# Graph attention on 4,096 nodes: another order of the degree-sorted tiles, the first group's h2 stored by SyncE, layer 1's indices carried in the gathered rows

**Profile.** The page is one execution under the profiler, slowest core; times in us unless marked ns, Lnnn a source line. Parts: engine busy times, 40 slices in busy tenths (PEclk is TensorE's granted clock), DMA queues, the critical chain, the costliest instruction groups (busy, mean ns, idle before and its releaser), DMA issues. The chain is left out here.

```text
span 967.3 us, 8291 instructions
## 1 busy us (share of the span) xinstructions
PE 619.0 (64%) x2112; PEld 336.9 (35%) x2112; DVE 590.7 (61%) x1575; ACT 284.8 (29%) x590; POOL 581.7 (60%) x571
## 2 busy tenths in 40 slices
PE   3888884777611334899266878794409668286763
PEld 3544442444311332555143445441204223032321
DVE  4589998899958155898437787775133444324331
ACT  4566552556300011335023425344011111101110
POOL 7888830140671477776547777714663777777772
PEclk9998896979855766999597889998659898788887
DMA  9999999899976519775537777614542666556662
GB/s 305 296 350 347 345 365 394 300 332 371 313 210 122 119 38 312 206 210 158 165 94 207 203 206 205 207 44 163 166 116 84 187 202 188 157 158 191 183 184 95
DMA packets 97381, 205.59 MB, mean 213 GB/s; under 512 B 23736, under 2 KB 25525, under 8 KB 97330
## 3 DMA queue, kind: packets, MB, share of 16 engines
q0 software_dynamic: 39008, 110.48, 39.2%
q1 hardware_dynamic: 53714, 85.89, 26.6%
q10 hardware_dynamic: 4608, 8.65, 2.5%
HBM read 183.90 MB, written 28.37 MB: 219 GB/s over the span
## 5 line engine op out<-in xcount | busy, mean ns | idle before, releaser
L1001 POOL DMA_INDIRECT arena<-table,idx_all x188 | 188.2, 1001 | 108.4 <-issue 56.0
L1373 PE MATMUL bank<-arena 128*128 128x512 f32 x312 | 164.0, 685 | 92.2 <-DMA arena<-table,idx_all 65.9
L1043 POOL DMA_INDIRECT arena<-table,idx_all x156 | 157.4, 1009 | 59.7 <-issue 43.3
L1454 DVE FIND_INDEX8 arena<-ones,arena 128x8 uint32<-128x520 f32 x256 | 177.4, 694 | 0.0
L1257 PE MATMUL bank<-arena 128*128 128x512 f32 x256 | 137.2, 685 | 32.1 <-ACT arena L1080 32.1
L1298 PE MATMUL bank<-ident,arena 128*128 128x128 f32 x752 | 94.1, 285 | 66.5 <-DVE arena L1567 66.5
L1373 PEld LDWEIGHTS bank<-arena 128*128 128x128 f32 x312 | 67.0, 222 | 189.1 <-issue 149.0
L1298 PEld LDWEIGHTS bank<-ident,arena 128*128 128x128 f32 x752 | 88.5, 148 | 86.2 <-DVE arena L1567 79.5
L961 POOL DMA_INDIRECT pair_adj<-in_adj_dram,pair_idx x80 | 102.0, 1275 | 25.4 <-issue 24.5
L1748 DVE TENSOR_TENSOR bank<-bank,x_all 128x512 f32<-128x512 f32 x32 | 22.3, 697 | 140.4 <-PE bank L1373 140.3
L1567 DVE TENSOR_TENSOR arena<-arena,bank 128x2048 f32<-128x2048 f32 (+8 forms) x32 | 105.2, 3287 | 1.1
(11 more groups left out here) (212 smaller groups left out, 831.1 us busy)
## 6 DMA issues: line engine op xcount, KB each, us to landing
arena<-in_adj_dram SPq DMA_DIRECT2D x31, 2048.0 KB, 15.7
table<-arena ACTq DMA_DIRECT2D x32, 264.0 KB
x_all<-in_x_dram SPq DMA_DIRECT2D x32, 256.0 KB, 12.4
arena<-table,idx_all POOLq DMA_INDIRECT x344, 3.7
arena<-in_adj_dram SPq DMA_DIRECT2D x2, 1024.0 KB, 6.8
score_dram<-zeros SPq DMA_DIRECT2D x8, 256.0 KB, 5.7
score_in<-score_dram SPq DMA_DIRECT2D x8, 256.0 KB, 3.4
pair_adj<-in_adj_dram,pair_idx POOLq DMA_INDIRECT x80, 6.3
```

Source lines behind the costliest of these rows:

```text
L1001: g.indirect_dma_start(ring[:, at + k, :], None, table0, bass.IndirectOffsetOnAxis(ap=idx_all[:, s, column:column + 1], axis=0), bounds_ch ...
L1043: g.indirect_dma_start(ring[:, RING1[s] + k, 0:D], None, table1, bass.IndirectOffsetOnAxis(ap=idx_all[:, s, k:k + 1], axis=0), bounds_chec ...
L1373: last = mm(bank[t % 4][:], edge_diag[t % 2][:, k, :], ring[:, RING1[t] + k, 0:D], start=(k == 0), stop=(k == caps(t) - 1))
L1454: found_at = v.max_index(found[u][:, g, :], ones8[:], adj_sb[b][:, g, :])
```

**Starting point.**

| | us |
|---|---|
| median of 3 runs | 969.48 (967.25 to 971.74) |
| profiled execution, its own time | 969.07 |
| its span | 967.3 |

**Reference program.**

```python
h = jnp.maximum(_layernorm(x), 0.0)
x = x + _L0_gnn_ref(h, adj, ...)      # layer 0
h = jnp.maximum(_layernorm(x), 0.0)
x = x + _L1_gnn_ref(h, adj, pairs, ...)  # layer 1; returned

def _L0_gnn_ref(x, adj, W, a1, a2, W1, b1, ...):
    Wh = jnp.einsum('nf,hfd->hnd', x, W)
    e = jax.nn.leaky_relu(e_src[:, :, None] + e_dst[:, None, :], 0.2)
    att = jax.nn.softmax(jnp.where(adj[None] > 0, e, NEG), axis=-1)
    h = jax.nn.elu(jnp.einsum('hnm,hmd->hnd', att, Wh))
    enc = jnp.transpose(h, (1, 0, 2)).reshape(x.shape[0], -1)
    ...                                # MLP of four layers, 512-256-128-256-512

def _L1_gnn_ref(h, adj, pairs, Wq, bq, Wk, bk):
    q, k = h[sub] @ Wq.T + bq, h[obj] @ Wk.T + bk     # 10000 pairs
    scores = zeros.at[:, sub, obj].set(att)           # att = (q*k).sum / 8, by head
    scores = jnp.where(adj == 0, -jnp.inf, scores)    # diagonal set to 1e-7
    return (softmax(scores).sum(axis=0) / 8) @ h
```

**Modification.** Both groups are put in another order: the caps of group 0 run 4, 5, 4, 5, 3, 5, 3, 6, 3, 6, 2, 7, 2, 8, 1, 15, and those of group 1 run 3, 6, 3, 5, 4, 5, 4, 5, 1, 15, 2, 8, 2, 7, 3, 6. The h2 of group 0 is stored by a plain DMA of SyncE, in sorted order, so that its rows in table1 stand at their sorted positions; group 1 is scattered by POOL as before, all behind the last gather of layer 0. Since layer 1's indices of group 0 nodes are now positions, a row of table0 gets a further column (its width goes from 528 to 530 floats), filled with the node's own number and, for group 0, overwritten by 2,048 writes of one float each with the position; VectorE copies that column of the gathered rows into `idx_all` in layer 0. The hit rows of layer 1 get their positions through a second gather. The records of group 0 are loaded by ScalarE's queue, their indices are made two adjacency tiles earlier, and the ranking of group 1 runs ahead of the second tile's exponents.

```diff
...
 SEGP = SEGW + 8
 SLOTS = 16
 BUFS = 4
-ROW = D + 2 * HEADS
+M = D + 2 * HEADS
+ROW = M + 2
 NPAIR = 10000
 PP = 125
 PCOL = NPAIR // PP
...
 GT = TILES // GROUPS
 GN = GT * P
 SORTED_CAPS = (15, 8, 7, 6, 6, 5, 5, 4, 4, 4, 3, 3, 3, 2, 2, 1)
-PLACE = tuple(min(2 * s + 1, 2 * GT - 2 - 2 * s) for s in range(GT))
-CAPS = tuple(SORTED_CAPS[PLACE.index(i)] for i in range(GT))
+PLACE = (tuple(max(GT - 1 - 2 * s, 2 * s - GT) for s in range(GT)),
+         tuple((min(2 * s + 1, 2 * GT - 2 - 2 * s) + GT // 2) % GT for s in range(GT)))
+CAPS = tuple(SORTED_CAPS[PLACE[g].index(i)] for g in range(GROUPS) for i in range(GT))
 NCLASS = SLOTS + 1
 RECW = SLOTS + 1
-NATW = SLOTS + 2
+NATW = SLOTS + 3
 QUAD = 4
 QUADS = TILES // QUAD
 RING = 26
...
 
 
 def caps(s):
-    return CAPS[s % GT]
+    return CAPS[s]
 
 
 def loads(s):
...
         std2_ready = sem("std2_ready")
         ln2_ready = sem("ln2_ready")
         h2_made = sem("h2_made")
+
+        h2_stored_first = adj_in
+        H2_BASE = 16 * (TILES // BUFS)
         h2_stored = [sem(f"h2_stored{n}") for n in range(QUAD)]
 
         hits_counted = sem("hits_counted")
...
             return eng.value_load(flag_i[0:1, 0:1], min_val=0, max_val=1)
 
         def dense0_sync(sp):
-            sp.dma_start(d_src_dst, table0_heads[:, :, D:ROW]).then_inc(g_src_in, 16)
+            sp.dma_start(d_src_dst, table0_heads[:, :, D:M]).then_inc(g_src_in, 16)
             with sp.Fori(0, HEADS) as h:
                 sp.dma_start(d_head, table0_heads[:, :, bass.ds(h * DH, DH)]).then_inc(g_head_in, 16)
                 with sp.Fori(0, TILES) as t:
...
                 if t == 3:
                     sp.dma_start(b4_row[:], b4.partition_broadcast(P)).then_inc(weights1_in, 16)
                 if t == 2:
-                    sp.wait_ge(dummy_made, 3)
+                    sp.wait_ge(dummy_made, 5)
                     sp.dma_start(table0_rows[TILES], dummy).then_inc(dummy_stored, 16)
-                if t == 26:
-                    load_records(0)
             sp.wait_ge(rank_ready, GROUPS)
             sp.dma_start(w1_sb, w1t.rearrange("(k p) n -> p k n", p=P)).then_inc(weights2_in, 16)
             sp.dma_start(w2_sb, w2t.rearrange("(k p) n -> p k n", p=P)).then_inc(weights2_in, 16)
...
                              ).then_inc(score_zeroed, 16)
             sp.wait_ge(score_zeroed, 16 * 8)
             sp.dma_start(bk_row[:], bk.partition_broadcast(P)).then_inc(late_in, 16)
+            for s in range(GT):
+                sp.wait_ge(h2_made, s + 1)
+                sp.dma_start(table1_rows[s], h2_sb[s % QUAD]).then_inc(h2_stored_first[s % QUAD], 16)
             sp.wait_ge(x2_ready, TILES)
             sp.dma_start(bq_row[:], bq.partition_broadcast(P)).then_inc(late_in, 16)
             sp.wait_ge(w1_summed, 2 * QUADS)
...
 
             for u in both:
                 pool.wait_ge(wh_stored[u], 16 * TILES // 2)
-            pool.wait_ge(dummy_stored, 16)
+            pool.wait_ge(dummy_stored, 32)
             pool.wait_ge(h_made, TILES)
             for s in range(TILES):
                 gather(s)
...
                 if s == 15:
                     pool.wait_ge(hit_idx_ready, 1)
                     pool.wait_ge(nat_stored, 16)
-                    g.indirect_dma_start(hit_nat[:], None, nat_dram,
-                                         bass.IndirectOffsetOnAxis(ap=hit_sub[:, 0:1], axis=0),
-                                         bounds_check=N - 1, oob_is_err=False).then_inc(hit_in, 16)
-                if s >= 18:
-                    scatter_h2(s - 18)
-            for s in range(TILES - 18, TILES):
+                    for rows, idx in ((hit_nat, hit_sub), (hit_nat_obj, hit_obj)):
+                        g.indirect_dma_start(rows[:], None, nat_dram, bass.IndirectOffsetOnAxis(ap=idx[:, 0:1], axis=0),
+                                             bounds_check=N - 1, oob_is_err=False).then_inc(hit_in, 16)
+            for s in range(GT, TILES):
                 scatter_h2(s)
 
             for n in range(QUAD):
-                pool.wait_ge(h2_stored[n], 16 * QUADS)
+                pool.wait_ge(h2_stored_first[n], H2_BASE + 16 * (GT // QUAD))
+                pool.wait_ge(h2_stored[n], 16 * ((TILES - GT) // QUAD))
+            pool.wait_ge(hit_idx_ready, 2)
             for n, idx in enumerate((hit_sub, hit_obj)):
                 g.indirect_dma_start(hit_h[n], None, table1, bass.IndirectOffsetOnAxis(ap=idx[:, 0:1], axis=0),
                                      bounds_check=N - 1, oob_is_err=False).then_inc(hit_in, 16)
...
                 if t >= 2:
                     act.wait_ge(wh_stored[u], 16 * (t // 2))
                 s.copy(wh_row[u][:, 0:D], bank[2 + u][:]).then_inc(wh_copied, 1)
-                s.copy(wh_row[u][:, D:ROW], bank[4 + u][:, 0:2 * HEADS]).then_inc(wh_copied, 1)
-                act.wait_ge(wh_copied, 2 * t + 2)
+                s.copy(wh_row[u][:, D:M], bank[4 + u][:, 0:2 * HEADS]).then_inc(wh_copied, 1)
+                if t == 0:
+                    act.wait_ge(dummy_made, 5)
+                s.copy(wh_row[u][:, M:M + 1], node[:, t, SLOTS:SLOTS + 1]).then_inc(wh_copied, 1)
+                act.wait_ge(wh_copied, 3 * t + 3)
                 act.dma_start(table0_rows[t], wh_row[u]).then_inc(wh_stored[u], 16)
 
             def spread(t):
...
                 turn_copy(t)
                 if t >= 1:
                     copy_table(t - 1)
+                if t == 26:
+                    for u in both:
+                        act.wait_ge(wh_stored[u], 16 * 12)
+                    act.wait_ge(rank_ready, 1)
+                    act.dma_start(table0[0:GN, :].rearrange("(t p) c -> p t c", p=P)[:, :, M:M + 1],
+                                  node[:, 0:GT, SLOTS + 2:SLOTS + 3], allow_slow_non_contiguous=True
+                                  ).then_inc(dummy_stored, 16)
+                    act.wait_ge(rec_stored[0], 16 * GT)
+                    act.dma_start(rec[:, 0:GT, :], rec_groups[0]).then_inc(rec_in, 16)
             copy_table(TILES - 1)
 
             def probabilities(t):
...
 
             def layer1_input(t):
                 act.wait_ge(ln2_ready, t // QUAD + 1)
-                if t >= QUAD:
-                    act.wait_ge(h2_stored[t % QUAD], 16 * (t // QUAD))
+                if QUAD <= t < GT + QUAD:
+                    act.wait_ge(h2_stored_first[t % QUAD], H2_BASE + 16 * (t // QUAD))
+                elif t >= GT + QUAD:
+                    act.wait_ge(h2_stored[t % QUAD], 16 * ((t - GT) // QUAD))
                 s.activation(h2_sb[t % QUAD], x_all[:, t, :], ACT.Relu, bias=ln2_shift[:, t:t + 1],
                              scale=ln2_scale[:, t:t + 1]).then_inc(h2_made, 1)
 
...
                 act.wait_ge(hit_turned, n + 1)
                 s.copy(hit_hT[n].rearrange("p k n -> p (k n)"), bank[4 + n][:]).then_inc(hit_hT_ready, 1)
             for n in range(QUAD):
-                act.wait_ge(h2_stored[n], 16 * QUADS)
+                act.wait_ge(h2_stored[n], 16 * ((TILES - GT) // QUAD))
 
             def late_exp(b):
                 act.wait_ge(soft_ready, b + 1)
...
                 u = t % 2
                 pe.wait_ge(hT_ready, t + 1)
                 if t >= 2:
-                    pe.wait_ge(wh_copied, 2 * t - 2)
+                    pe.wait_ge(wh_copied, 3 * t - 3)
                 for k in range(KC):
                     mm(bank[2 + u][:], hT[u][:, k, :], w0_sb[:, k, :], start=(k == 0), stop=(k == KC - 1))
                 for k in range(KC):
...
                 pe.wait_ge(class_ready, n + 1)
                 flat = onehot.rearrange("p c t -> p (c t)")
                 if n == 1:
-                    pe.wait_ge(wh_copied, 2 * TILES)
+                    pe.wait_ge(wh_copied, 3 * TILES)
                 mm(bank[6][:, 0:NCLASS * GT], before[:], flat, start=True, stop=True)
                 mm(bank[7 - 3 * n][:, 0:NCLASS * GT], ones[:], flat, start=True, stop=True).then_inc(class_summed, 1)
 
...
                     pe.wait_ge(flags_ready, 1)
                     mm(bank[5][:, 20:21], ones[:], flag_f[:, 0:1], start=True, stop=True).then_inc(flags_summed, 1)
 
-            pe.wait_ge(hit_in, 48)
+            pe.wait_ge(hit_in, 64)
             for n in both:
                 for k in range(KC):
                     last = turn(bank[4 + n][:, k * P:(k + 1) * P], hit_h[n][:, k * P:(k + 1) * P], ident[:])
...
                     dve.wait_ge(consts_made, N_CONSTS)
                     seq(v.tensor_scalar(node[:, :, SLOTS], self_key[:], -1.0, None, ALU.add))
                     link(v.tensor_scalar(pad_key[:], self_key[:, 0:1], float(N), None, ALU.add))
+                    dve.wait_ge(dummy_made, 3)
+                    v.tensor_scalar(dummy[:, M:M + 1], pad_key[:], -1.0, None, ALU.add).then_inc(dummy_made, 1)
+                    seq(v.tensor_scalar(node[:, :, SLOTS + 2], self_key[:], -1.0, None, ALU.add))
+                    link(v.memset(wh_row[0][:, M:ROW], 0.0))
```

(30 more changed lines are left out.)

**Forecast.** The prediction took layer 0 to be bound by POOL's issue of indirect DMAs and its two stops on the full 26-slot ring. Layer 0 -44 and layer 1 -6 gave 969.5 - 50 = about 920 us, range 898 to 945.

**Outcome.** New time over old: 1.0304, so slower.

The changed kernel took 998.23 us (median of 4 runs, 994.93 to 1000.99) beside 968.37 for the kernel before: ratio 1.0304, 95% interval 1.0253 to 1.0356. It is 3% slower. The span of the profiled execution is 998.9 us, 31.6 more than before.

A forecast was written before the change was run, and what follows sets the result against it.

The forecast's parts named there:

- The first stop shrinks by 22 us: Layer 0: POOL's 28.5 us stop on the full ring, from 294.4 us, at the 15-neighbour tile standing second, shrinks by 22 us.
- The second stop shrinks by 6 us: Layer 0: POOL's 18.3 us stop at the like tile of group two shrinks by 6 us.
- five tiles that fit at the start: Layer 0: the new order starts with tiles of 5, 6, 5 and 6 rows; five tiles fit in the ring.
- Scatters of h2 that leave POOL, 18 us: Layer 0: 16 of 32 scatters of h2 leave POOL, 14 of them between gathers: 14 x 1.3 = 18 us.
- The gathers start 6 us earlier: Layer 0: indices come two adjacency tiles earlier, but gathers also wait for the table, so this gives 6 us.
- account of the slower side: Writes delay adjacency 20 us, 15-neighbour tiles stall the ring as long as before, wider rows slow gathers: 978 us; slower 0.03.
- Wider rows and extra copies within the error: Wider table rows, 2,048 single-word writes and extra copies cost little in sum, within the error of the other terms.
- the third term of the slower account: On the slower side: rows of 2,120 bytes slow every gather; part of the 978 us, slower given 0.03.
- 8 us given back to a fuller TensorE and VectorE: Layer 0: a fuller pipe runs into TensorE and VectorE, both 37 of 40 us busy where POOL is fed: 8 back.
- The tail stays: Layer 0: the tail behind the last gather stays as it was.
- Layer 1 gains 6 us: Layer 1: POOL waits 14.0 us for TensorE; with small tiles first, slots come free after less work: -6 us.

**Why the prediction was wrong.**

The forecast was 50 us faster, 920 us; the kernel became 3% slower, 998 against 968. The main cause is the new order of the tiles in a ring of 26 slots (one slot for each gathered row of a tile). In layer 0 POOL now stops four times in mid-order because the ring has no free slots, 19.6 + 17.5 + 11.3 + 21.1 = 69.5 us, where the kernel before stopped for 4.8 and 18.3. Three runs show it: undoing the order alone in the changed kernel gave 956.2 us (ratio 0.9896 to the kernel before, where the changed kernel has 1.0304, so the order costs some 40 us), the order alone in the kernel before gave 996.5 (1.0286), and a ring of 31 slots in the changed kernel gave 930.8 (0.9623).

- **The first stop shrinks by 22 us: right, and too small.** All of the 28.5 us went, and four small stops, 7.9 us in sum, came in the same group. It was the order that did it: with the order alone, the second group's ranking left where it was, no such stop is left either, while with the old order and the ranking moved it was still 21.9 us.
- **The second stop shrinks by 6 us: this is the step that failed.** It took the stop of a 15-neighbour tile for a matter of what stands at the head of the order. It is one of slots: its 16 rows (15 neighbours and the node) are 62% of the ring. With the 9 and 2 rows ahead of it group one's big tile needs 27 slots, and with the 4 and 7 rows behind it 27 again. So it stops POOL twice, once ahead of it, until the tile just before is summed (19.6 us), and once behind it, until its own rows are gathered, scaled and summed (17.5). While POOL then fetched the 16 rows, TensorE ran nothing in 24.9 us. In the old order this tile stood second, ahead of which the ring was empty; moved to the end of the group it has full neighbours on both sides. The prediction spoke of five tiles that fit at the start and never laid out the slots of the rest, which the code gives without any run. Stops for TensorE went from 52.5 to 78.3 us. Against the changed kernel in the old order (47.9 us) they are 30.4 more: 15.2 at group one's big tile, 7.3 at group two's, the rest in short ones. How much hangs on where the tiles lie, and how much on the number of slots, two runs tell: with other first slots in the same 26 the kernel took 980.7 us, the 19.6 us stop still 15.7 and the 17.5 still 17.6; with 31 slots they were 15.5 and 1.2.
- **Scatters of h2 that leave POOL, 18 us: right.** Without stops, layer 0's gathers took 300.9 us before and 283.7 in the changed kernel, 301.2 with the order alone, 285.2 with everything but the order. But the kernel didn't gain as much: beside the old order the rest of the change was worth 1.0%, beside the new one nothing that could be measured. In the trace of the changed kernel, beside that of the order alone, POOL issues for 17.5 us less; stops longer by 6.1 us, a start later by 6.9 and a tail longer by 2.7 took most of it back.
- **The gathers start 6 us earlier: wrong in sign.** They started 8.7 us later in the profiled execution (276.1 for 267.4); the traces of the five kernels with this same front lie between 269.7 and 276.1, so part of it is spread. The 2,048 single-word writes took 18.4 us to land and held up the load of the sorted records behind them, 19.0 us for 7.1; VectorE waited 7.3 us for it, and its issue held ScalarE for 8.4 us instead of 1.5. Without the writes the first gather began at 265.3 and the kernel took 987.4 us, 0.9% less. The earlier indices themselves bring little: without the writes they are ready 13.9 us earlier than in the kernel before, but the gathers start only 2.1 us earlier, as they wait 12.7 us for the table. The prediction named that wait and still counted 6 us. It had put the writes within the error; they were in its account of the slower side, at 20 us, and as the main cause they are refuted. The Trainium skill, page "DMA: Bandwidth & Descriptors", section "Specifications", says that transfers under 512 bytes fall below line rate and that the engine then reads, modifies and writes. The trace agrees with the first part: 8 KB in single words landed in 18.4 us, while stores of 265 KB in rows of 2,120 bytes on the same queue, between 200 and 260 us, landed in 7.0. What the engine does inside no run here shows.
- **Wider rows and extra copies within the error: right for the gathers.** A gather of layer 0 still costs POOL 1,001 ns, and over both layers a gather lands after 3.8 us in the median, before 3.7, so rows of 2,120 bytes, the third term of the slower account, did not slow them.
- **8 us given back to a fuller TensorE and VectorE: open.** With 26 slots the pipe never got fuller. With 31 POOL was held back 18.2 us in all of layer 0, 15.5 of them ahead of group one's big tile, and VectorE was at work for 15.4 of the 16 us around that stop. Whether its pace or the missing slots set the length wasn't separated. Elsewhere the two engines kept up.
- **The tail stays: nearly.** It grew from 62.6 to 67.2 us. It is 67.1 us with the new order and 31 slots and 63.5 with the old order and 31, so the order sets most of it; which of the last tiles does it wasn't tried.
- **Layer 1 gains 6 us: wrong.** It took 293.6 us for 283.9. The wait that the prediction looked at did shrink, but by half of what it said: POOL's gathers waited 11.1 us for TensorE instead of 14.0, 9.1 of them now ahead of the big tile of group one. What it left out are the other waits of POOL. It comes to the scatter of the first output after 17 rows, not 26, and waits there for 12.3 us instead of 6.4, and 3.0 us ahead of the store of the pairs' scores where it had not waited. With the order alone layer 1 took 292.9 us, so this is the order too. With 31 slots the 9.1 us went and layer 1 took 284.2; a wait of 12.7 us ahead of the first output stayed.

The account of the slower side named both causes, writes and rings stalled "as long as before", and gave 978 us. Stops longer than before, as they came, 25.8 us more in sum, were not in that account.

What stays open: of the order's 40 us with 26 slots some 15 remain with 31 (there the old order took 918.9 us, ratio 0.9466, and the new one 930.8), of which the traces place 6.6 in layer 0's gathers, 3.6 in the tail and 3.4 in layer 1. The larger ring also made the old order faster, by some 40 us, so its 67 us are not all due to the new order. Sizes from 27 to 30 weren't tried, nor a ring with a place for both 16-row tiles' neighbours in full.

**What to carry to other kernels.**

Where tiles of unequal size share a ring, write down for each tile its slots and the tile that it must wait for, before judging an order. A piece that is over half of the ring stopped the issuing engine on both sides where it had full neighbours, and it cost less where the ring was empty anyway: 21.9 us near the start of the order, 37.1 in the middle, in two kernels that differ in nothing but the order. Then look at the size of the ring and at the places in it: here five slots more were worth 67 us in the new order, and other places in the same 26 slots 18 us. Last, time saved on an engine is not yet time saved in the kernel. Some 17 us of issue taken off POOL were worth 1.0% beside one order and nothing measurable beside the other, so parts of a change have to be measured with and without each other.

**What the runs showed of the hardware.**

A plain store of SyncE of 256 KB (128 rows of 2 KB) took 0.33 us of its queue to issue and landed in 3.7 us (median of 16). The same by POOL as an indirect DMA took 1.0 us of POOL and 0.3 us until the next, and landed in 3.1.

A load of 136 KB on ScalarE's queue behind 2,048 writes of four bytes landed 12 us later than alone (19.0 us for 7.1), although the writes carry only 8 KB, and its issue took 8.4 us of ScalarE instead of 1.5. In the five traces with these writes they landed in 14.3 to 18.4 us, the load in 14.2 to 19.0, and its issue took 4.6 to 8.4. So a small transfer in single words held back what was issued behind it, and the engine that issued it.
